# Where the last two groups' statistics, supports and results are done: three engines' order at the end of the layer stage

## The chip, the cores and the metric

The kernel runs on the eight cores of one Trainium2 chip. Each core has five engines that run their own instruction lists and wait for one another by semaphores: TensorE (PE, matmuls into PSUM banks), VectorE (DVE), ScalarE (ACT), GpSimd (POOL) and SyncE (SP, which issues DMAs). The 128 batches are split into eight slices of 16; the cores don't talk to each other. The metric is the device time of one execution in microseconds (us), which the slowest core sets. A profiled execution also gives the trace of each core; the rows here are those of the slowest, core 3.

## The reference, cut to what matters

```python
# layer 0: x is [128, 128, 256], adj [128, 128, 128]
h = relu(bn1(conv1(x)));  h = bn2(conv2(h))          # 17 taps along the nodes
x_conv = relu(h + x)
A = exp(-dist) * adj;  x_nmp = A @ relu(x @ w_msg.T + b_msg)
r = sigmoid(gi_r + gh_r);  z = sigmoid(gi_z + gh_z)   # gi from (x_conv, x_nmp), gh from x
n = tanh(gi_n + r * gh_n)
x = layernorm(x + (1 - z) * n + z * x)                # over the 256 features
# layer 1
support = x @ weight
x = layernorm(x + adj @ support + bias)
```

All of it is float32. The kernel splits each factor of a matmul into a high part (rounded to TensorE's fast format) and a low part (the rest), and adds three products: high by high, high by low, low by high.

## The kernel before, in words

A first stage transforms the rows and the taps of the convolution, a second multiplies the spectra. The layer stage, of which this is the end, works on groups of four batches (`GB` = 4, so `GROUPS` = 4 on each core); a tile of a group is 128 partitions by 512 columns, four batches side by side. The 256 features are two halves k = 0, 1 while features lie on the partitions. `steps` runs `step(g, ...)` for g = 0 to 5 on every engine, and each engine's list is written out by hand in that function: in one step stand the gates of group g (`now`), the first norm and the supports of group g - 1 (`behind`) and the second layer's end of group g - 2 (`last`). An engine takes its instructions strictly in that order, and a wait holds up all that stand behind it. SP's and POOL's lists are written in the same manner.

The change concerns steps 3, 4 and 5. In step 3 the gates of the last group are formed; its last half (k = 1) of the z gate is summed in two parts of 256 columns, part 0 for batches 0 and 1, part 1 for batches 2 and 3 (`z_parts`). ScalarE takes the tanh of each part (`z_tanh`, L1102). VectorE blends: `blend` (L1374 to L1393) forms x - n and x + n (L1381, L1382) once the candidate n is there (ScalarE, L1071), and then for each part u = 0.5 * ((z + 1) * (x - n) + (x + n)) in two instructions (L1390, L1393), with the low half of u's k = 0 between the parts (L1372). u is the row ahead of the first norm. Its high part is a copy on ScalarE (`u_high`, L1081), its low part for k = 1 a subtraction on GpSimd (L918).

Step 3 also ends group 2: VectorE forms its second layer's sums y (L1410) and their moments (L1397, L1402), GpSimd turns variances into 1 / deviation (L910, L912), and `results(2)` on VectorE (L1420 to L1426) writes the four results, ahead of `blend(1)`. SP stores them as one transfer (L835). GpSimd meanwhile forms the low part of the last group's adjacency (L898).

Step 4 is the first norm and the supports of the last group. TensorE (`last_rows`, L1770 to L1818) turns u into rows (L1745) and multiplies u by the layer's weight (L1783): supports by k = 0 first, then by k = 1 with u's high parts for both pairs of batches, and then with u's low parts for both pairs; after each pair's low parts it reports that pair (`pe_sup`). VectorE takes the statistics of the first pair (two `bn_stats`, L1397, and two `bn_aggr`, L1402), then of the second. ScalarE takes the square root of variance + eps for each pair (`deviations`, L1124), VectorE the inverse (L1433), and `shift` = -mean / deviation (L1500). ScalarE scales the supports and rounds them to their high part (`support_high`, L1110), VectorE forms the low part (`support_low`, L1456). The normed rows x2 of batches 0 and 1 come from ScalarE (L1117), those of batches 2 and 3 from VectorE (`rows_beside`, L1503), ahead of all four low parts. The square root needs another function table on ScalarE than tanh; a one-element square root behind the first part of `u_high` (L1083) has it loaded ahead of need.

In step 5 TensorE (`last_graph`) adds adj @ support for batches 0 and 1 (L1549), their rows x2 (L1827), and the same for batches 2 and 3. VectorE and ScalarE take the second norm of each (`graph_moments`, `inverse`, `last_shift`, `last_result`), and three DMAs store the last group. Of this order only the waits on the moved instructions are touched.

Of the kernel before, what the change touches and what calls it, by code (L numbers as in the profile page):

```python
# [13 lines left out]
P = 128  # L14
KT = 2
# [521 lines left out]
def products_and_layers(nc, weights, spectra, ready, work_space, free, xT, adjT, sources, products_f, out):  # L537

    with ExitStack() as ctx:
# [51 lines left out]
        rstd = sb("rstd", [P, 3, GB])  # L591
        shift = sb("shift", [P, 2, GB])
        x2 = sb("x2", [P, GB, D])
# [115 lines left out]
        for name in ("x_high", "x_low", "yf_high", "yf_low", "xc_sum", "xc", "xc_high", "xc_low", "spread", "e", "a",  # L709
# [5 lines left out]
                     "pe_yf", "conv_nodes", "pe_convT", "pe_uT", "pe_sup", "pe_out", "bl_rows", "x2_beside", "pe_rows",  # L715
                     "yshift", "res_beside", "u_low_beside"):
            S[name] = sem("q_" + name)
# [44 lines left out]
        def _(sp):  # L762
# [52 lines left out]
            def step(g, i, now, ahead, behind, last):  # L815
# [9 lines left out]
                if last:  # L825
                    for batches in (range(GB),) if behind else (range(0, 2), range(2, 3)):
                        cut = slice(batches.start, batches.stop)

                        if g - 2 == GROUPS - 1 and batches.start == 0:
                            sp.wait_ge(S["res_beside"], 2)  # L830
                        elif g - 2 == GROUPS - 1:
                            sp.wait_ge(S["res"], GB * (g - 2) + 1)
                        else:
                            sp.wait_ge(S["res"], GB * (g - 1))
                        sp.dma_start(out[bass.ts(g - 2, GB)][cut].rearrange("b n d -> n b d"), res_of(g - 2)[:, cut]).then_inc(s_out, 16)  # L835

            steps(step)

            sp.wait_ge(s_out, 16 * (GROUPS + 2))

# [98 lines left out]
        def _(act):  # L939
# [113 lines left out]
            def step(g, i, now, ahead, behind, last):  # L1053
# [19 lines left out]
                def u_high(m, k, *parts):  # L1073

                    for part, (cut, _) in enumerate(z_parts(m, k)):
                        if parts and part not in parts:
                            continue
                        act.wait_ge(S["u_done"], KT * m + k + 1 + part)

                        wait(act, S["pe_sup"], m)  # L1080
                        act.activation(up[0][:, k, cut], u[:, k, cut], ACT.Copy).then_inc(S["u_high"], 1)  # L1081
                        if (m, k, part) == (GROUPS - 1, KT - 1, 0):
                            act.activation(unread[:], eps[:, 0:1], ACT.Sqrt)  # L1083

# [11 lines left out]

                def z_tanh(k):
                    if k == 0:
                        wait(act, S["zdiff"], KT * g)
                    for part, (cut, sums) in enumerate(z_parts(g, k)):  # L1100
                        act.wait_ge(S["pe_z"], KT * g + k + 1 + part)
                        act.activation(z[:, k, cut], sums, ACT.Tanh, bias=bg[:, 1, k:k + 1], scale=0.5).then_inc(S["z_tanh"], 1)  # L1102

                def support_high():

                    for b in range(GB):
# [3 lines left out]
                        act.activation(supp[0][:, b, :], support_of(g - 1, b), ACT.Identity,  # L1110
                                       scale=rstd[:, 0, b:b + 1]).then_inc(S["sup_high"], 1)

                def last_rows():
# [60 lines left out]
                if behind and not now:  # L1174
                    u_high(g - 1, 1)
                    for batches in result_parts(g - 1):
                        deviations(0, "moments", "var", batches)
                    support_high()
                    last_rows()
                if last and not behind:  # L1180
                    last_results()
# [10 lines left out]
                if now:  # L1192
                    u_high(g, 0)
                    z_tanh(1)

            steps(step)

        @block.vector
        def _(dve):
# [156 lines left out]
            def step(g, i, now, ahead, behind, last):  # L1356
# [107 lines left out]
                if last and not behind:  # L1464
# [9 lines left out]
                                      ALU.subtract, ALU.mult).then_inc(S["res"], 1)  # L1474
                if behind:

                    for part, batches in enumerate(result_parts(g - 1)):
                        dve.wait_ge(S["pe_uT"], g + part)
                        norm_stats(0, lambda b: row_banks(now)[b // 2][:, (b % 2) * D:(b % 2 + 1) * D], "stats", "moments", g - 1, batches)
                if g == 0:  # L1480
# [5 lines left out]
                if behind:  # L1486
# [8 lines left out]
                    else:  # L1495

                        for part in range(2):
                            inverse(0, "var", "rstd", part)
                        dve.wait_ge(S["rstd"], g)
                        dve.scalar_tensor_tensor(shift[:, 0, 0:2], moments[:, 0, 0:2, 0], -1.0, rstd[:, 0, 0:2], ALU.mult, ALU.mult).then_inc(S["shift"], 1)  # L1500

                        def rows_beside(b):
                            dve.tensor_scalar(x2[:, b, :], row_banks(now)[1][:, (b - 2) * D:(b - 1) * D], moments[:, 0, b, 0:1],  # L1503
                                              rstd[:, 0, b:b + 1], ALU.subtract, ALU.mult).then_inc(S["x2_beside"], 1)

                        dve.wait_ge(S["rstd"], g + 1)
                        for b in range(2, GB):
                            rows_beside(b)
                        support_low()
                if now:  # L1510
# [18 lines left out]
                if now and not ahead:  # L1529
                    results(g - 1)  # L1530
                if ahead:
# [12 lines left out]
        def _(pe):  # L1544
# [150 lines left out]
            def step(g, i, now, ahead, behind, last):  # L1695
# [74 lines left out]
                def last_rows():  # L1770
# [32 lines left out]
                    for part, batches in enumerate(halves):  # L1803
                        pe.wait_ge(S["u_high"], KT * g + part)
                        for b in batches:
                            support(b, KT - 1, ((0, 0), (0, 1)))
                    for part, batches in enumerate(halves):
                        pe.wait_ge(S["u_low_beside"], part + 1)
# [199 lines left out]
```

## Time and profile before

| what | value |
|---|---|
| time, median of three executions | 279.51 us (279.49 to 280.5) |
| time of the profiled execution | 279.55 us |
| span of its slowest core | 277.7 us (others 275.0 to 277.7) |
| granted TensorE clock of that core | 0.996 |
| TensorE busy | 262.0 us, 94% of the span |
| VectorE busy | 202.2 us, 73% |
| ScalarE busy | 148.1 us, 53% |
| GpSimd busy | 87.3 us, 31% |
| store of a group's results | 512 KB, 2.9 us from issue to landing |

The span is the time from the first to the last instruction of a core; the execution's own time holds a little more around it. Busy shares are means over stages with different limits, so they say little of the last 20 us, where the engines take turns. For those one reads the chain of waits (which work ended last, and what released it) and each engine's timeline, with the start of an instruction, its duration and, in brackets, the idle time ahead of it and who ended that.

### The profile page before, as it was taken

To read this page: it belongs to the slowest core of one execution; us is meant where nothing else is said; L and a number is where in the kernel's file an instruction comes from. 1 tells how busy PE (TensorE), PEld (TensorE's weight loads), DVE (VectorE), ACT (ScalarE), POOL (GpSimd) and SP (SyncE) were. 2 spreads that over 40 slices of the span, in tenths; PEclk is the share of its full clock that TensorE was granted. 3 is DMA by queue.
4 is the path that set the end of the run, shared out by engine and by line. 5 is a ranking of instruction groups with operands and counts; after the bars stand their busy time and mean duration, and the time that the engine had idled before them with its cause. 6 is when DMAs were issued, how large, how long until landed. Compare 5 with 4: busy or idle time off the path is not lost.

```text
span 277.7 us, 4249 instructions; the slowest of 8 cores (275.0 to 277.7 us)
## 1 busy us (share of the span) xinstructions
PE 262.0 (94%) x1520; PEld 228.2 (82%) x1520; DVE 202.2 (73%) x440; ACT 148.1 (53%) x266; POOL 87.3 (31%) x95
## 2 busy tenths in 40 slices
PE   8698999999999999997989999999999999999972
PEld 8487999997888788875868888888887888898971
DVE  0885777843538675964864979686999859998884
ACT  2465888875347664625755542748242754233463
POOL 2236666802658354010000027100084100290420
PEclk9999999999999999999999999999999999999998
DMA  5884445003878553283310040220400300003202
GB/s 112 235 208 97 129 138 142 32 0 87 233 236 214 173 138 128 88 210 120 117 39 0 0 151 2 76 77 2 143 8 0 115 1 0 4 1 113 77 1 76
DMA packets 18697, 25.84 MB, mean 93 GB/s; under 512 B 2036, under 2 KB 11892, under 8 KB 18676
## 3 DMA queue, kind: packets, MB, share of 16 engines
q1 hardware_dynamic: 18532, 25.44, 32.1%
q8 instruction: 12, 0.20, 0.3%
q10 hardware_dynamic: 144, 0.13, 0.1%
q14 instruction: 9, 0.07, 0.1%
HBM read 19.27 MB, written 6.29 MB: 92 GB/s over the span
## 4 chain that ended last, share of the span: by engine, by line
PE 65%; DVE 15%; DMA 7%; ACT 5%; issue 4%; SPq 2%; POOL 1%; DVEq 0%; ACTq 0%; POOLq 0%
PE gl_gate L1549 22%; PE gl_gate L1587 10%; PE gl_work L1549 10%; PE gl_work L482 5%; PE gl_work L1587 4%; DMA tr_x<-xT 3%; PE gl_work L496 3%; DMA gl_spectra_in<-products_f 3%; PE gl_gate L482 2%; PE gl_gate L463 2%; PE gl_work L1631 1%; PE gl_work L463 1%; DVE gl_u L1390 1%; DVE gl_x L1493 1%; PE gl_work L1644 1%
## 5 line engine op out<-in xcount | busy, mean ns | idle before, releaser
L922 POOL TENSOR_TENSOR gl_rstd<-gl_moments,gl_eps 128x4 f32<-128x4 f32 x3 | 1.7, 556 | 84.3 <-DVE gl_moments L1402 84.3
L753 POOL TENSOR_TENSOR hf_low<-spectra,hf_high 128x512 fp32r<-128x512 f32 x14 | 19.3, 1383 | 24.6 <-ACT hf_high L943 24.6
L323 POOL TENSOR_TENSOR tr_taps_low<-tr_taps,tr_taps_high 128x512 fp32r<-128x512 f32 (+1 forms) x11 | 17.0, 1553 | 13.8 <-DVE tr_taps_high L423 13.8
L379 DVE TENSOR_TENSOR taps_spectrum_low<-gl_work,taps_spectrum_high 128x448 fp32r<-128x448 f32 x24 | 14.8, 622 | 5.7 <-ACT taps_spectrum_high L343 5.6
L1549 PE MATMUL gl_gate<-x_high,w_hh_high 128*128 128x512 f32 (+1 forms) x46 | 17.9, 389 | 0.0
L1549 PE MATMUL gl_gate<-gl_nmp_high,w_ih_high 128*128 128x512 f32 (+1 forms) x46 | 17.8, 386 | 0.0
L943 ACT ACTIVATE hf_high<-spectra 128x512 fp32r<-128x512 f32 x14 | 8.8, 631 | 16.5 <-PE gl_gate L1587 16.5
L1549 PE MATMUL gl_gate<-x_low,w_hh_high 128*128 128x512 f32 (+1 forms) x46 | 17.6, 382 | 0.0
L1549 PE MATMUL gl_gate<-x_high,w_hh_low 128*128 128x512 f32 (+1 forms) x46 | 17.5, 381 | 0.0
L1549 PE MATMUL gl_gate<-gl_nmp_high,w_ih_low 128*128 128x512 f32 (+1 forms) x46 | 17.5, 380 | 0.0
L1549 PE MATMUL gl_gate<-gl_xc_high,w_ih_low 128*128 128x512 f32 (+1 forms) x46 | 17.5, 380 | 0.0
L1549 PE MATMUL gl_gate<-gl_nmp_low,w_ih_high 128*128 128x512 f32 (+1 forms) x46 | 17.5, 380 | 0.0
L1549 PE MATMUL gl_gate<-gl_xc_low,w_ih_high 128*128 128x512 f32 (+1 forms) x46 | 17.5, 380 | 0.0
L1549 PE MATMUL gl_gate<-gl_xc_high,w_ih_high 128*128 128x512 f32 (+1 forms) x46 | 17.5, 380 | 0.0
L343 ACT ACTIVATE taps_spectrum_high<-gl_work 128x448 fp32r<-128x448 f32 x24 | 14.0, 585 | 5.3 <-PE gl_work L482 4.6
L1587 PE MATMUL gl_gate<-taps_spectrum_high,hf_high 128*128 128x512 f32 (+1 forms) x48 | 14.9, 392 | 0.0
L1587 PE MATMUL gl_gate<-taps_spectrum_low,hf_high 128*128 128x512 f32 (+1 forms) x48 | 14.8, 390 | 0.0
L1587 PE MATMUL gl_gate<-taps_spectrum_high,hf_low 128*128 128x512 f32 (+1 forms) x48 | 14.8, 390 | 0.0
L1071 ACT ACTIVATE gl_n<-gl_r,bg 128x512 f32<-128x512 f32 x8 | 5.8, 724 | 16.6 <-DVE gl_r L1366 16.6
L1059 ACT ACTIVATE gl_r<-gl_gate,bg 128x512 f32<-128x512 f32 x7 | 4.8, 686 | 15.4 <-PE gl_gate L1549 15.4
L329 POOL TENSOR_TENSOR tr_x_low<-tr_x,tr_x_high 128x512 fp32r<-128x512 f32 x8 | 10.5, 1311 | 7.0 <-ACT tr_x_high L338 7.0
L904 POOL TENSOR_TENSOR gl_x2b<-gl_x,bl 128x256 f32<-128x256 f32 x12 | 11.6, 999 | 2.2 <-DVE gl_x L1493 2.2
(338 smaller groups left out, 888.9 us busy)
## 6 DMA issues: line engine op xcount, KB each, us to landing
products_f<-yf_out SPq DMA_DIRECT2D x16, 256.0 KB, 2.8
gl_spectra_in<-products_f SPq DMA_DIRECT2D x6, 512.0 KB, 3.7
tr_taps<-taps SPq DMA_DIRECT2D x7, 384.0 KB, 4.5
tr_taps<-taps SPq DMA_DIRECT2D x8, 256.0 KB, 4.2
tr_x<-xT SPq DMA_DIRECT2D x8, 256.0 KB, 4.4
x<-xT SPq DMA_DIRECT2D x4, 512.0 KB, 4.5
w_ih_raw<-w_ihT SPq DMA_DIRECT2D x4, 384.0 KB, 4.6
out<-gl_res SPq DMA_DIRECT2D x3, 512.0 KB, 2.9
```

The costliest lines, as they stand in the source:

```text
L323: pool.tensor_tensor(taps_low_in[q % 2][:, cut], taps_in[q % 2][:, cut], taps_high_in[:, cut].bitcast(F32), ALU.subtract).then_inc(s_il, 1)
L329: pool.tensor_tensor(xp[q % 2][1][:], x[q % 2][:], xp[q % 2][0][:].bitcast(F32), ALU.subtract).then_inc(s_xl, 1)
L343: act.activation(weights_of(0, g), transformed(g), ACT.Copy).then_inc(s_th, 1)
L379: dve.tensor_tensor(weights_of(1, g), transformed(g), weights_of(0, g).bitcast(F32), ALU.subtract).then_inc(s_tl, 1)
L463: nc.tensor.matmul(to, xp[i][l][:, k, b * P:(b + 1) * P], w[r][:, k, :], start=n == 0, stop=False)
L482: mm = nc.tensor.matmul(transformed(g)[:, rows], l, r[:], start=n == 0, stop=n == len(terms) - 1)
L496: mm = nc.tensor.matmul(f_banks[k][:, b * D:(b + 1) * D], hp[i][l][:, b, k * P:(k + 1) * P], dft[r][:], start=n == 0, stop=n == 2)
L753: engine.tensor_tensor(hf[f % 2][1], spectra[:, :, 2 * f:2 * f + 2, :], hf[f % 2][0].bitcast(F32), ALU.subtract).then_inc(done, 1)
L904: pool.tensor_tensor(x2b[:, b, :], x2[:, b, :], bl1[:], ALU.add).then_inc(S["x2b"], 1)
L943: act.activation(hf[f % 2][0], spectra[:, :, 2 * f:2 * f + 2, :], ACT.Copy).then_inc(s_hh, 1)
L1549: mm = nc.tensor.matmul(out_, l, r_, start=first and j == 0, stop=last and j == len(calls) - 1)
L1587: mm = nc.tensor.matmul(bank_[:, parts], hf[f % 2][l][:, k, r_, :], weights[m][:, cut, 0:D], start=j == 0, stop=j == 5)
```

## The change

- ScalarE writes the four results of group 2 instead of VectorE: as y * (1 / deviation) + shift, with both as pointers. Two are written in step 3 between the two parts of the z tanh, two at the end of step 4. VectorE forms the shift for them in one instruction of 128 x 4 elements. SP stores the results in two transfers of two batches.
- On ScalarE the high part of u, part 0, stands between the two parts of the z tanh in step 3, and the one-element square root behind the second part.
- On VectorE the statistics of step 4 are taken for batches 0 and 1, then for batch 2, then inverse and shift of the first pair, then statistics of batch 3 and the second pair's inverse. On ScalarE the first high support stands between the two square roots.
- On VectorE the rows of batch 2 stand ahead of the low parts of supports 0 and 1, and the rows of batch 3 ahead of those of supports 2 and 3.
- On TensorE the last products of the first pair's supports (u's low part) come ahead of the second pair's.

```diff
 # SP, step 4: two stores for group 2
-                    for batches in (range(GB),) if behind else (range(0, 2), range(2, 3)):
+                    for batches in (range(GB),) if now else (range(0, 2), range(2, GB)) if behind else (range(0, 2), range(2, 3)):
...
-                            sp.wait_ge(S["res"], GB * (g - 1))
+                            sp.wait_ge(S["res"], GB * (g - 2) + batches.stop)
 # ScalarE
-                        if (m, k, part) == (GROUPS - 1, KT - 1, 0):
-                            act.activation(unread[:], eps[:, 0:1], ACT.Sqrt)
...
+                def results_beside(m, batches):
+
+                    act.wait_ge(S["yshift_beside"], 1)
+                    act.wait_ge(s_out, 16 * m)
+                    for b in batches:
+                        act.activation(res[:, b, :], y[:, b, :], ACT.Identity, bias=shift[:, 2, b:b + 1],
+                                       scale=rstd[:, 1, b:b + 1]).then_inc(S["res"], 1)
...
                 if behind and not now:
-                    u_high(g - 1, 1)
-                    for batches in result_parts(g - 1):
-                        deviations(0, "moments", "var", batches)
-                    support_high()
+                    u_high(g - 1, 1, 1)
+                    deviations(0, "moments", "var", range(0, 2))
+                    support_high(range(0, 1))
+                    deviations(0, "moments", "var", range(2, GB))
+                    support_high(range(1, 2))
+                    support_high(range(2, GB))
                     last_rows()
+                    results_beside(g - 2, range(2, GB))
...
                     u_high(g, 0)
+                if ahead:
                     z_tanh(1)
+                elif now:
+                    z_tanh(1, 0)
+                    results_beside(g - 1, range(0, 2))
+                    u_high(g, 1, 0)
+                    z_tanh(1, 1)
+                    act.activation(unread[:], eps[:, 0:1], ACT.Sqrt)
 # VectorE, step 4
-                        for part in range(2):
-                            inverse(0, "var", "rstd", part)
+                        node_moments(range(0, 2))
+                        node_moments(range(2, 3))
+                        inverse(0, "var", "rstd", 0)
                         dve.wait_ge(S["rstd"], g)
                         dve.scalar_tensor_tensor(shift[:, 0, 0:2], moments[:, 0, 0:2, 0], -1.0, rstd[:, 0, 0:2], ALU.mult, ALU.mult).then_inc(S["shift"], 1)
...
+                        node_moments(range(3, GB))
+                        inverse(0, "var", "rstd", 1)
                         dve.wait_ge(S["rstd"], g + 1)
-                        for b in range(2, GB):
-                            rows_beside(b)
-                        support_low()
+                        rows_beside(2)
+                        support_low(range(0, 2))
+                        rows_beside(3)
+                        support_low(range(2, GB))
 # VectorE, step 3
                 if now and not ahead:
-                    results(g - 1)
+                    dve.wait_ge(S["yrstd"], g)
+                    dve.scalar_tensor_tensor(shift[:, 2, :], moments[:, 1, :, 0], -1.0, rstd[:, 1, :], ALU.mult, ALU.mult).then_inc(S["yshift_beside"], 1)
 # TensorE, last_rows
                         pe.wait_ge(S["u_high"], KT * g + part)
                         for b in batches:
                             support(b, KT - 1, ((0, 0), (0, 1)))
-                    for part, batches in enumerate(halves):
                         pe.wait_ge(S["u_low_beside"], part + 1)
                         for b in batches:
                             mm = support(b, KT - 1, ((1, 0),))
```

`node_moments(batches)` holds the wait for the turned rows and the `bn_stats` and `bn_aggr` of those batches, as they stood before.

## Rows read from the trace of the kernel before

**Rows 1.** Chain of waits, last 20 us: start us, us, engine, tile, line, count.
```profile
259.37 1.95 DVE gl_res L1425 x4
...
263.84 0.43 DVE gl_u L1390
...
264.29 0.84 DVE gl_u L1393
...
269.13 0.95 PE gl_work L1549 x6
270.07 0.86 PE gl_work L1827 x4
```

**Rows 2.** Timeline of VectorE, 259 to 263 us: start, us, instruction, shapes, [idle before].
```profile
259.37 0.98 DVE L1425 TENSOR_SCALAR gl_res<-gl_y,gl_moments,gl_rstd 128x256 f32<-128x256 f32 x1
...
261.25 0.67 DVE L1381 TENSOR_TENSOR gl_u<-x,gl_n 128x512 f32<-128x512 f32 x1
...
262.89 0.43 DVE L1393 SCALAR_TENSOR_TENSOR gl_u<-gl_u,gl_n 128x256 f32<-128x256 f32 x1
```

**Rows 3.** Timeline of ScalarE, 259 to 266 us.
```profile
259.49 0.72 ACT L1071 ACTIVATE gl_n<-gl_r,bg 128x512 f32<-128x512 f32 x1 [2.31 <-DVE gl_r L1366]
...
260.85 0.48 ACT L1102 ACTIVATE gl_zg<-gl_gate,bg 128x256 f32<-128x256 f32 x1
263.01 0.48 ACT L1102 ACTIVATE gl_zg<-gl_gate,bg 128x256 f32<-128x256 f32 x1 [1.68 <-PE gl_gate L1549]
263.38 0.41 ACT L1081 ACTIVATE gl_u_high<-gl_u 128x256 fp32r<-128x256 f32 x1
263.81 1.28 ACT L1083 ACT_TABLE_LOAD   x1
...
265.21 0.40 ACT L1081 ACTIVATE gl_u_high<-gl_u 128x256 fp32r<-128x256 f32 x1
```

**Rows 4.** Timeline of GpSimd, 258 to 267 us.
```profile
258.90 1.30 POOL L898 TENSOR_TENSOR gl_xc_low<-gl_adj_o,gl_xc_high 128x512 fp32r<-128x512 f32 x1
263.87 0.98 POOL L918 TENSOR_TENSOR gl_u_low<-gl_u,gl_u_high 128x256 fp32r<-128x256 f32 x1 [3.67 <-ACT gl_u_high L1081]
265.69 0.74 POOL L918 TENSOR_TENSOR gl_u_low<-gl_u,gl_u_high 128x256 fp32r<-128x256 f32 x1 [0.84 <-ACT gl_u_high L1081]
```

**Rows 5.** Timeline of TensorE, 265 to 267 us.
```profile
265.19 0.44 PE L1745 MATMUL gl_gate<-ident,gl_u 128*128 128x128 f32 x2 [0.43 <-DVE gl_u L1393]
...
266.54 0.28 PE L1783 MATMUL gl_work<-w_low,gl_u_high 128*128 128x256 f32 x1
```

**Rows 6.** Timelines of VectorE and ScalarE, 266 to 269 us.
```profile
266.01 0.40 DVE L1397 BATCH_NORM_STATS2 gl_stats<-gl_gate 128x6 f32<-128x256 f32 x1
266.13 0.30 ACT L1124 ACTIVATE gl_rstd<-gl_moments,gl_eps 128x2 f32<-128x2 f32 x1 [0.52 <-DVE gl_moments L1402]
267.06 0.30 ACT L1124 ACTIVATE gl_rstd<-gl_moments,gl_eps 128x2 f32<-128x2 f32 x1 [0.64 <-DVE gl_moments L1402]
267.34 1.57 ACT L1110 ACTIVATE gl_sup_high<-gl_work,gl_rstd 128x256 fp32r<-128x256 f32 x4
267.47 0.14 DVE L1500 SCALAR_TENSOR_TENSOR gl_shift<-gl_moments,gl_rstd 128x2 f32<-128x2 f32 x1
267.59 1.00 DVE L1503 TENSOR_SCALAR gl_x<-gl_gate,gl_moments,gl_rstd 128x256 f32<-128x256 f32 x2
268.51 0.48 DVE L1456 SCALAR_TENSOR_TENSOR gl_sup_low<-gl_work,gl_rstd,gl_sup_high 128x256 fp32r<-128x256 f32 x1
268.78 0.59 ACT L1117 ACTIVATE gl_x<-gl_gate,gl_shift,gl_rstd 128x256 f32<-128x256 f32 x1
```

**Rows 7.** Timelines of ScalarE and VectorE, 272 to 274 us, the second norm's end.
```profile
272.06 0.30 ACT L1124 ACTIVATE gl_rstd<-gl_moments,gl_eps 128x2 f32<-128x2 f32 x1 [2.23 <-DVE gl_moments L1402]
272.12 0.43 DVE L1397 BATCH_NORM_STATS2 gl_stats<-gl_work 128x6 f32<-128x256 f32 x1
273.61 0.30 ACT L1124 ACTIVATE gl_rstd<-gl_moments,gl_eps 128x2 f32<-128x2 f32 x1
```

More of the change, by code:

```diff
@@ L591, in products_and_layers @@
         rstd = sb("rstd", [P, 3, GB])
-        shift = sb("shift", [P, 2, GB])
+        shift = sb("shift", [P, 3, GB])
         x2 = sb("x2", [P, GB, D])
@@ L715, in products_and_layers @@
                      "pe_yf", "conv_nodes", "pe_convT", "pe_uT", "pe_sup", "pe_out", "bl_rows", "x2_beside", "pe_rows",
-                     "yshift", "res_beside", "u_low_beside"):
+                     "yshift", "res_beside", "u_low_beside", "yshift_beside"):
             S[name] = sem("q_" + name)
@@ L833, in step @@
                         else:
-                            sp.wait_ge(S["res"], GB * (g - 1))
+                            sp.wait_ge(S["res"], GB * (g - 2) + batches.stop)
                         sp.dma_start(out[bass.ts(g - 2, GB)][cut].rearrange("b n d -> n b d"), res_of(g - 2)[:, cut]).then_inc(s_out, 16)
             steps(step)
-            sp.wait_ge(s_out, 16 * (GROUPS + 2))
+            sp.wait_ge(s_out, 16 * (GROUPS + 3))
         @block.gpsimd
@@ L1095, in last_adj_high, with z_tanh @@
                     act.activation(adj_parts(g)[0], adj_o[:], ACT.Copy).then_inc(S["adj_high"], 1)
-                def z_tanh(k):
+                def z_tanh(k, *parts):
                     if k == 0:
@@ L1100, in z_tanh, with support_high @@
                     for part, (cut, sums) in enumerate(z_parts(g, k)):
+                        if parts and part not in parts:
+                            continue
                         act.wait_ge(S["pe_z"], KT * g + k + 1 + part)
                         act.activation(z[:, k, cut], sums, ACT.Tanh, bias=bg[:, 1, k:k + 1], scale=0.5).then_inc(S["z_tanh"], 1)
-                def support_high():
-                    for b in range(GB):
+                def support_high(batches=range(GB)):
+                    for b in batches:
                         if b % 2 == 0:
@@ L1111, in support_high @@
                                        scale=rstd[:, 0, b:b + 1]).then_inc(S["sup_high"], 1)
+                def results_beside(m, batches):
+                    act.wait_ge(S["yshift_beside"], 1)
+                    act.wait_ge(s_out, 16 * m)
+                    for b in batches:
+                        act.activation(res[:, b, :], y[:, b, :], ACT.Identity, bias=shift[:, 2, b:b + 1],
+                                       scale=rstd[:, 1, b:b + 1]).then_inc(S["res"], 1)
                 def last_rows():
@@ L1474, in step, with node_moments @@
                                       ALU.subtract, ALU.mult).then_inc(S["res"], 1)
[L1475 to L1479, printed above, removed]
+                def node_moments(batches=range(GB)):
+                    dve.wait_ge(S["pe_uT"], g + (0 if now else batches.start // 2))
+                    norm_stats(0, lambda b: row_banks(now)[b // 2][:, (b % 2) * D:(b % 2 + 1) * D], "stats", "moments", g - 1, batches)
+                if behind and now:
+                    node_moments()
                 if g == 0:
```

## The prediction

> **What bounds the kernel now.** I read the chain of waits first, from the end backwards, then the timelines of VectorE, ScalarE, GpSimd and TensorE over the last 20 us, because every edit falls there. Until the last group's gates are nearly done the chain is mostly TensorE, and nothing of the change lies there. Behind that the reader is to see VectorE: it writes the four results of the third group (1.95 us) and only then begins the blend of the last gate half; the blend's last two steps for part 1 take 0.43 and 0.84 us, and at 269.13 TensorE takes over [rows 1]. The two steps are the same operation on the same shape, and for part 0 the second one took 0.43 [rows 2]. TensorE's part after 269.13 runs without a gap, 0.95 us of neighbour sums and then 0.86 us of residuals [rows 1]. So the time when the first low support is written (268.51 + 0.48 [rows 6]) sets the end, and the question is by how much that moment moves.
>
> **The results leave VectorE.** The first of the four took 0.98 us from 259.37 and so ended at 260.35 [rows 2]; GpSimd's subtraction beside it ended at 260.20 [rows 4]. I read that as VectorE held until GpSimd was through. In their place stands one 128x4 multiplication, which reads two tiles too and is issued at the same moment. It can end at 259.5 (its like took 0.14 [rows 6]) or, held in the same way, at 260.35. The candidate's tanh ends at 259.49 + 0.72 = 260.21 [rows 3], and the blend needs it. So the blend's first subtraction starts at 260.25 to 260.35 instead of 261.25 [rows 2]: 0.9 to 1.0 us earlier, I take 0.95. Part 0 of the blend, which ended at 262.89 + 0.43 = 263.32 [rows 2], then ends at 262.37. The z tanh that it needs ends at 260.85 + 0.48 = 261.33 [rows 3], before its third step begins (about 261.5).
>
> **Part 1 can't follow by as much.** It needs the second z tanh, which waits for TensorE and runs from 263.01 to 263.49 [rows 3]. VectorE used that only at 263.84 [rows 1], so 0.32 us is to be had here (263.52 instead of 263.84). The rest comes from the 0.84: GpSimd's low half of u, part 0, ran from 263.87 for 0.98 us, to 264.85, beside it, and the same operation alone took 0.74 [rows 4]. It is now released earlier. Part 0 done at 262.37, the copy on ScalarE from 262.43 to 262.84 (0.41 [rows 3]), GpSimd from 262.92 to 263.66, or to 263.90 if it again takes 0.98. Step 3 of part 1 ends at 263.52 + 0.42 = 263.94 or, held, 0.28 behind GpSimd (265.13 - 264.85 is what a held one needed): 263.94 or 264.18. Step 4 comes after that at 0.43 and ends at 264.40 or 264.64, before 265.13. The bounds are 0.49 and 0.73 us earlier, and if the collision stayed whole, 0.32. I take 0.73: GpSimd's nearest row without a neighbour is 0.74.
>
> **The results on ScalarE.** No row has this operation from this memory; the nearest is the Identity with bias and scale as pointers, 0.59 us for one of two [rows 6]; two cost 1.0 us if they overlap a little, as neighbours on ScalarE do, and 1.2 if not. From the plain copy (0.41 [rows 3]) upwards nothing speaks for less than 0.8. ScalarE is idle for 1.68 us ahead of the second z tanh [rows 3]. It starts at 261.33, ends at 262.35 to 262.5, and the copy of part 0 fits until 262.9: covered by 0.1 to 0.2 us. Without the cover each further tenth delays the tanh by a tenth. The second pair stands behind the x2 rows in the next stage, where ScalarE idles 2.23 us [rows 7]: 1.0 to 1.2 us in it cost nothing. Its wait for the earlier store is met by then. SP now stores in two halves; the second is issued near 270.2, and SP's next issue comes 3 us later. VectorE loses nothing by it.
>
> **The table load.** It is moved from behind the part 0 copy to behind the second z tanh. Before: 263.81 to 265.09, with the copy of part 1 at 265.21 [rows 3]. Now: 263.51 to 264.79, and the copy at 264.91 to 265.31, 0.3 earlier although its input is there at 264.40. The half microsecond it waits is hidden, since the statistics' square root, next on ScalarE, isn't due before 265.40. In the row the load starts 0.02 us after the operation ahead of it ended (263.38 + 0.41 = 263.79). The Trainium skill's page "ScalarE: Activation LUTs", section "What ACT_TABLE_LOAD costs", gives 1283 ns for the load and adds a drain of about 1380 ns, some 2.66 us for a switch. The load agrees with the trace, the drain does not show in it; an estimate by that page would put the copy at 266.3 and the end 0.4 us later than before (rival b).
>
> **Statistics and supports pair by pair.** TensorE's turn of part 1 moves from 265.19 by 0.73 to 264.46. The slots behind it are the same matmuls in another order; the sixth matmul behind the four of the lower half ended at 266.54 + 0.28 = 266.82 [rows 5], and in the new order that one completes the first pair: 266.09. VectorE's first pair of statistics gives the square root at 266.13 [rows 6] - 0.73 = 265.40. The third batch's statistics, begun at 266.01 [rows 6], begin at 265.28. What follows on VectorE now (one statistic, inverse, shift, one statistic) is just what the last group does at the end: 272.12 until the root at 273.61, 1.49 us [rows 7]. So the second root runs at 266.77, 0.29 us earlier than 267.06 [rows 6]: the reordering gives back 0.44 of the 0.73. On ScalarE the first high support now stands ahead of that root and waits for TensorE (266.09) and the first inverse: 266.1 to 266.6, 0.2 us of slack.
>
> From the root to the rows of batch 2 it was 267.59 - 267.06 = 0.53 us, in which the shift at 267.47 had its slot of 0.12 [rows 6] that is now elsewhere; I take 0.47. Rows at 267.24. Then only one batch of rows stands ahead of the first low support instead of two: half of 268.51 - 267.59 = 0.46 [rows 6]. The second high support, which it also needs, follows the root and is done near 267.5 (four took 1.57 [rows 6]). First low support at 267.70 instead of 268.51: **0.8 us earlier**, with 0.75 to 0.85 by how the shift's slot counts.
>
> What is late next: low supports 3 and 4 come after the rows of batch 3, and end near 269.4 and 269.8. TensorE wants the third after 0.95 + 0.86 us, begun at 268.33 and overlapping a little: near 269.8, then the fourth 0.4 later. ScalarE's x2 rows (0.59 each [rows 6]) end at 268.7 and 269.2, for residuals due at 269.1 and 269.5. All hidden by about 0.4 us, so the rest of the chain moves whole.
>
> **Sum.** The profiled execution took 279.55 us for a span of 277.7, 1.85 around it, which the change doesn't touch. 279.55 - 0.80 = 278.75; it lies 0.04 above the median of 279.51, so 278.7.
>
> **Rivals.** (a) The collision stays, or ScalarE's new order costs: results of over 0.65 us each push the copy, GpSimd's subtraction and the second z tanh back, or the second root waits behind the first high support. For it: the margins are 0.1 to 0.2 us. Against it: each has a row that fits. A whole collision leaves 0.32 of the 0.73; a root that waits until all supports were complete, as they were, loses 0.5. The gain is then 0.1 to 0.5: 279.2. (b) Slower: the table load stalls behind the tanh. ScalarE is held, the copy of part 1 and then the first root come late. It costs nothing up to some 0.2 us of stall (the root is late after 0.09, which is 265.40 - 265.31, and the inverse has a tenth more, as it stands behind a statistic); then inverse, shift and last statistic follow one to one, and at 1.0 us the whole gain is gone. A stall as long as the load itself (1.28 [rows 3]) costs 1.1 us and puts the end 0.3 us later than before: 279.8. Against it: 0.02 us between copy and load [rows 3]. The drain in the section of the Trainium skill named above (page "ScalarE: Activation LUTs") would be such a stall, a tenth longer. (c) The change does what it says but not for the time, since cores differ and the slowest sets it: 279.5. Against it: the work moved is the same on each core. (d) More than 0.9: only if the z tanh came earlier, which TensorE sets; nothing speaks for it.
>
> **Numbers.** Forecast (gain 0.5 to 0.9) 0.63; (a) 0.18; (b) 0.07; (c) 0.09; (d) 0.03. The range 278.1 to 279.6 takes in the forecast, (a) and most of (c), and half a microsecond for what a median of few runs moves. A measurement here tells some 0.5%, 1.4 us, from no change. The cases bound the gain at 0.9 and the loss at 0.4, so within 0.5% gets 0.88; faster 0.06 and slower 0.06 are left to what the trace didn't show me.
>
> **What would show it.** Right: the last blend's fourth step takes 0.43 and ends 0.7 before its place relative to TensorE's last gate matmul; the second z tanh still follows that matmul at once; the load begins 0.02 behind it; TensorE's first neighbour sum comes 0.8 earlier on that scale, and the tail from there on has the same length. Wrong: an 0.8 in that fourth step or the third (collision), a z tanh that starts late (results too long), a hole on ScalarE between tanh and load, or TensorE waiting for low support 3, which would mean that the rows between the low parts took the gain back.

## The result

The changed kernel takes 278.95 us (median of 12 executions) where the kernel before took 279.91 (12 beside them); the ratio is 0.9961, 95% interval 0.9942 to 0.9979. By the ratio that is 1.1 us faster with 0.5 us of uncertainty either way. One execution of each kernel (282.74 and 311.1 us) and one further down fell into a slower state of the chip and are left out of the ratios; without them the two medians are 278.86 and 279.83. A second timing of the same kernel further down gave 0.9979 (0.9953 to 1.0005).

The whole time hides what can be read exactly in the traces. The last gate matmul of the last group ends between 259.6 and 262.3 us on the eight cores of the profiled run after, between 260.2 and 263.0 before; up to there the two kernels issue the same work, except the results, their shift and one copy, none of them on TensorE. Counted from that matmul's end the cores agree to a few hundredths, up to the last operation of VectorE and ScalarE; the end of the span, which holds the last store too, still scatters by 0.1 to 0.5 us between them. So I use that clock: **t** is the time since the end of the last gate matmul. Before, TensorE's first neighbour sum (the first matmul of adj @ support) starts at t = 6.15 on all cores to within 0.01, the last operation of VectorE and ScalarE ends at 11.92 and the last instruction at 14.77 (medians of the cores); after, at 5.38, 11.15 and 13.97. The tail is 0.77 us shorter at the first sum and at the last operation, and 0.80 at the end.

The page after, for its slowest core, and the two ends of that stretch on TensorE:

```profile
span 276.3 us, 4253 instructions; the slowest of 8 cores (273.5 to 276.3 us)
...
PE 261.2 (95%) x1520; PEld 228.5 (83%) x1520; DVE 201.4 (73%) x438; ACT 150.1 (54%) x270; POOL 87.1 (32%) x95
```

```profile
262.03 0.28 PE L1573 MATMUL gl_gate<-gl_xc_high,w_ih_low 128*128 128x256 f32 x1
...
267.70 0.36 PE L1573 MATMUL gl_work<-gl_sup_high,gl_xc_high 128*128 128x256 f32 x1 [1.06 <-DVE gl_sup_low L1474]
```

t = 0 is 262.31 on this core. The chain of waits after, in the rows that answer to [rows 1]:

```profile
262.35 0.49 ACT gl_zg L1102
...
262.86 0.44 DVE gl_u L1408
...
263.32 0.42 DVE gl_u L1411
...
266.08 0.31 ACT gl_rstd L1132
...
266.62 0.54 DVE gl_x L1523
267.16 0.40 DVE gl_sup_low L1474
...
267.70 0.95 PE gl_work L1573 x6
268.64 0.86 PE gl_work L1850 x4
```

The results have left the chain. It now runs from the gate matmuls into the second z tanh, and VectorE takes that up 0.02 us later; the blend's fourth step takes 0.42 instead of 0.84. The tail on TensorE has the lengths it had: 0.95 and 0.86.

VectorE, ScalarE and GpSimd after, beside [rows 2 to 4] and [rows 6]:

```profile
258.72 0.85 DVE L1554 SCALAR_TENSOR_TENSOR gl_shift<-gl_moments,gl_rstd 128x4 f32<-128x4 f32 x1
259.59 0.69 DVE L1399 TENSOR_TENSOR gl_u<-x,gl_n 128x512 f32<-128x512 f32 x1
...
261.26 0.42 DVE L1411 SCALAR_TENSOR_TENSOR gl_u<-gl_u,gl_n 128x256 f32<-128x256 f32 x1
...
262.86 0.43 DVE L1408 SCALAR_TENSOR_TENSOR gl_u<-gl_zg,gl_u 128x256 f32<-128x256 f32 x1 [0.58 <-ACT gl_zg L1102]
...
264.62 0.40 DVE L1415 BATCH_NORM_STATS2 gl_stats<-gl_gate 128x6 f32<-128x256 f32 x1
...
265.87 0.18 DVE L1420 BATCH_NORM_AGGREGATE gl_moments<-gl_stats 128x2 f32<-128x6 f32 x1
...
267.08 0.86 DVE L1474 SCALAR_TENSOR_TENSOR gl_sup_low<-gl_work,gl_rstd,gl_sup_high 128x256 fp32r<-128x256 f32 x2
```

```profile
258.83 0.73 ACT L1071 ACTIVATE gl_n<-gl_r,bg 128x512 f32<-128x512 f32 x1 [2.30 <-DVE gl_r L1384]
...
260.57 1.09 ACT L1118 ACTIVATE gl_res<-gl_y,gl_shift,gl_rstd 128x256 f32<-128x256 f32 x2
261.71 0.42 ACT L1081 ACTIVATE gl_u_high<-gl_u 128x256 fp32r<-128x256 f32 x1
262.35 0.48 ACT L1102 ACTIVATE gl_zg<-gl_gate,bg 128x256 f32<-128x256 f32 x1 [0.22 <-PE gl_gate L1573]
262.85 1.28 ACT L1212 ACT_TABLE_LOAD   x1
264.14 0.21 ACT L1212 ACTIVATE gl_unread<-gl_eps 128x1 f32<-128x1 f32 x1
264.25 0.40 ACT L1081 ACTIVATE gl_u_high<-gl_u 128x256 fp32r<-128x256 f32 x1
264.74 0.30 ACT L1132 ACTIVATE gl_rstd<-gl_moments,gl_eps 128x2 f32<-128x2 f32 x1
265.47 0.48 ACT L1110 ACTIVATE gl_sup_high<-gl_work,gl_rstd 128x256 fp32r<-128x256 f32 x1 [0.44 <-PE gl_work L1807]
266.08 0.30 ACT L1132 ACTIVATE gl_rstd<-gl_moments,gl_eps 128x2 f32<-128x2 f32 x1
...
268.31 1.10 ACT L1118 ACTIVATE gl_res<-gl_y,gl_shift,gl_rstd 128x256 f32<-128x256 f32 x2
270.63 0.30 ACT L1132 ACTIVATE gl_rstd<-gl_moments,gl_eps 128x2 f32<-128x2 f32 x1 [1.22 <-DVE gl_moments L1420]
```

```profile
258.25 1.30 POOL L898 TENSOR_TENSOR gl_xc_low<-gl_adj_o,gl_xc_high 128x512 fp32r<-128x512 f32 x1
262.21 0.73 POOL L918 TENSOR_TENSOR gl_u_low<-gl_u,gl_u_high 128x256 fp32r<-128x256 f32 x1 [2.66 <-ACT gl_u_high L1081]
```

The reader is to see four things: the shift that replaced four results was held until GpSimd's subtraction ended (258.25 + 1.30 = 259.55, the shift at 259.57); both results and the copy fit ahead of the second z tanh with 0.22 us to spare; GpSimd is through with part 0 at 262.94, 0.08 us after the blend's third step was issued, which still took 0.43; and ScalarE idles 1.22 us behind the last two results.

### The profile page after: what moved, and what is told of

It is laid out like the page before. It is cut to its first block, busy times and chain, and to the rows that moved or that the text cites. A ratio compares the mean times of both kernels' runs of the same rounds, so it can differ in the third digit from the quotient of the medians.

```text
span 276.3 us, 4253 instructions; the slowest of 8 cores (273.5 to 276.3 us)
## 1 busy us (share of the span) xinstructions
PE 261.2 (95%) x1520; PEld 228.5 (83%) x1520; DVE 201.4 (73%) x438; ACT 150.1 (54%) x270; POOL 87.1 (32%) x95
## 4 chain that ended last, share of the span: by engine, by line
PE 65%; DVE 13%; DMA 8%; ACT 6%; issue 4%; SPq 1%; POOL 1%; DVEq 0%; ACTq 0%; POOLq 0%
PE gl_gate L1573 22%; PE gl_work L1573 11%; PE gl_gate L1611 9%; PE gl_work L482 5%; DMA x<-xT 4%; PE gl_work L1611 4%; DMA tr_x<-xT 3%; PE gl_work L496 3%; PE gl_gate L482 2%; PE gl_gate L463 2%; PE gl_work L1655 1%; PE gl_work L463 1%; DVE gl_u L1408 1%; PE gl_work L1668 1%; DVE gl_x L1512 1%
```

## The experiments

Nine kernels, each profiled once, are compared on the clock t: medians over the eight cores, which lie within 0.02 us for the first sum, and for the end within 0.1 to 0.5. Their whole times say little: t = 0 itself fell between 259.5 and 267.5 us on the cores of these runs.

| kernel | first neighbour sum, t | last instruction ends, t |
|---|---|---|
| before | 6.15 | 14.77 |
| changed | 5.38 | 13.97 |
| results on VectorE again | 6.31 | 14.89 |
| copy of part 0 behind the tanh | 5.86 | 14.44 |
| both rows ahead of the low parts | 5.83 | 14.42 |
| TensorE's order of before | 5.61 | 14.19 |
| statistics whole | 5.04 | 13.65 |
| statistics whole, TensorE's order of before | 5.13 | 13.73 |
| before with the results alone on ScalarE | 5.90 | 14.50 |
| first pair carried through | 4.66 | 13.56 |
| the same, rows of batch 3 on ScalarE | 4.66 | 13.52 |

**Results on VectorE again.** My theory was the prediction's: the results' place held the blend. The rival was that the new order of statistics, supports and rows carries the gain.

```diff
-                    results_beside(g - 2, range(2, GB))
...
-                    results_beside(g - 1, range(0, 2))
...
-                    dve.wait_ge(S["yrstd"], g)
-                    dve.scalar_tensor_tensor(shift[:, 2, :], ...)
+                    results(g - 1)
```

> The changed kernel with one thing undone: VectorE writes the third group's four results again, ahead of the last blend. All times are counted from the end of the last gate matmul, where the changed kernel's first neighbour sum starts at 5.38 us (before: 6.15). Theory (the results' place on VectorE is what held the blend): the blend's part 0 is done at 0.35 as before, the copy on ScalarE now stands ahead of the second z tanh and pushes it to about 0.75 to 1.2, GpSimd's subtraction falls on the blend again, the blend ends 0.9 later than in the changed kernel, near 2.35, and the first neighbour sum starts at 6.2 to 6.35, later than even before the change. Rival (the order of statistics, supports and rows carries the gain): at most 5.6.

Measured 6.31: worse than before the change. The rows are the slowest core's, with t = 0 at 264.22:

```profile
264.60 0.42 ACT L1081 ACTIVATE gl_u_high<-gl_u 128x256 fp32r<-128x256 f32 x1 [2.02 <-DVE gl_u L1409]
264.92 0.46 ACT L1102 ACTIVATE gl_zg<-gl_gate,bg 128x256 f32<-128x256 f32 x1
...
265.09 0.74 POOL L918 TENSOR_TENSOR gl_u_low<-gl_u,gl_u_high 128x256 fp32r<-128x256 f32 x1 [3.64 <-ACT gl_u_high L1081]
...
265.41 0.70 DVE L1406 SCALAR_TENSOR_TENSOR gl_u<-gl_zg,gl_u 128x256 f32<-128x256 f32 x1 [0.24 <-ACT gl_zg L1102]
```

The tanh starts 0.70 after the matmul, since the copy stands ahead of it and its input is late, and GpSimd falls on the third step. From the blend's end to the first sum it is 3.95 us here, as in the changed kernel, and 3.99 before: the other parts of the change can't make up for it, so the rival falls.

**The copy of part 0 behind the second z tanh.** It keeps the results on ScalarE and takes away only the earlier release of GpSimd.

```diff
-                    u_high(g, 1, 0)
                     z_tanh(1, 1)
+                    u_high(g, 1, 0)
```

> The changed kernel with the copy of u's high part, part 0, moved from ahead of the second z tanh to behind it; the results stay on ScalarE. Theory (0.42 us of the gain is a collision with GpSimd that its earlier release removes): the blend's third step still starts at 0.55, but GpSimd starts near 0.92 and the fourth step takes 0.84 to 0.95 us instead of 0.42; the first neighbour sum starts at 5.8 to 5.9. Rival (the 0.84 was something else, or the wait alone counts): the fourth step takes 0.42 and the first neighbour sum stays at 5.4.

Measured 5.86, with t = 0 at 263.35:

```profile
263.76 0.41 ACT L1081 ACTIVATE gl_u_high<-gl_u 128x256 fp32r<-128x256 f32 x1
...
264.25 0.74 POOL L918 TENSOR_TENSOR gl_u_low<-gl_u,gl_u_high 128x256 fp32r<-128x256 f32 x1 [3.66 <-ACT gl_u_high L1081]
...
264.36 0.91 DVE L1411 SCALAR_TENSOR_TENSOR gl_u<-gl_u,gl_n 128x256 f32<-128x256 f32 x1
```

The fourth step takes 0.91 instead of 0.42 and ends 0.28 behind GpSimd (265.27 and 264.99). So the 0.84 of [rows 1] was that collision, and the place of the copy is worth 0.48 of the gain.

**Results alone.** One part on the kernel before, to see whether it holds by itself.

```diff
+                    z_tanh(1, 0)
+                    results_beside(g - 1, range(0, 2))
+                    z_tanh(1, 1)
...
                     last_rows()
+                    results_beside(g - 2, range(2, GB))
...
-                    results(g - 1)
+                    dve.wait_ge(S["yrstd"], g)
+                    dve.scalar_tensor_tensor(shift[:, 2, :], ...)
```

> The kernel before with one part of the change alone: the four results on ScalarE (two between the parts of the z tanh, two at the end of step 4) and the shift for them on VectorE; copies, table load, statistics, supports and rows as before. Theory: the blend's third step starts at 0.55 instead of 0.87, but the copy of part 0 is late as before, GpSimd meets the fourth step (0.9 us), and the blend ends at 1.91 instead of 2.16. First neighbour sum 5.9 instead of 6.15, end 14.5 instead of 14.77: 0.25 of the 0.78. Rival (the results alone carry it): first neighbour sum 5.4 to 5.5.

Measured 5.90, end 14.50, with t = 0 at 263.44:

```profile
263.98 0.42 DVE L1406 SCALAR_TENSOR_TENSOR gl_u<-gl_zg,gl_u 128x256 f32<-128x256 f32 x1 [0.58 <-ACT gl_zg L1104]
...
264.33 0.74 POOL L918 TENSOR_TENSOR gl_u_low<-gl_u,gl_u_high 128x256 fp32r<-128x256 f32 x1 [3.66 <-ACT gl_u_high L1081]
264.44 0.91 DVE L1409 SCALAR_TENSOR_TENSOR gl_u<-gl_u,gl_n 128x256 f32<-128x256 f32 x1
```

The results alone give 0.25 to 0.27 us; the blend's third step starts earlier (t = 0.54) and the fourth meets GpSimd. Only together with the copy do they give all of the 0.73.

**Rows ahead again.**

```diff
                         rows_beside(2)
-                        support_low(range(0, 2))
                         rows_beside(3)
-                        support_low(range(2, GB))
+                        support_low()
```

> The changed kernel with the rows of batches 2 and 3 both ahead of all four low parts again. Theory (the rows between the low parts are worth one row operation): the first low support ends 0.46 us later, the first neighbour sum starts at 5.84, the end moves by the same 0.46. Rival (TensorE's tail waits for supports 3 and 4 anyway): the first neighbour sum moves and the end by less than 0.2.

Measured 5.83 and 14.42: both 0.45 later. One row operation ahead of the first low support costs its whole slot, since TensorE waits for nothing else.

**TensorE's order of before.**

```diff
                             support(b, KT - 1, ((0, 0), (0, 1)))
+                    for part, batches in enumerate(halves):
                         pe.wait_ge(S["u_low_beside"], part + 1)
```

> The changed kernel with TensorE's order of before: both pairs' products of the high part of u ahead of either pair's products of the low part. Theory: the first pair of supports is complete at about 3.6 instead of 3.12, the first high support on ScalarE starts at 3.64 instead of 3.16 and with it the second square root, queued behind, at about 4.02 instead of 3.77; the first neighbour sum starts at 5.63. Rival (the supports are ahead of need): unchanged, 5.38.

Measured 5.61, with t = 0 at 262.81:

```profile
266.45 0.48 ACT L1110 ACTIVATE gl_sup_high<-gl_work,gl_rstd 128x256 fp32r<-128x256 f32 x1 [0.92 <-PE gl_work L1807]
266.83 0.29 ACT L1132 ACTIVATE gl_rstd<-gl_moments,gl_eps 128x2 f32<-128x2 f32 x1
```

The high support waits 0.92 us for TensorE and the second square root is queued behind it. In the changed kernel that wait is 0.44 and ends before the root is due. The part is worth 0.23.

**Statistics whole.** The prediction had counted that taking the statistics batch by batch gives back 0.44 of what the blend gained. If so, this part of the change is a loss, and undoing it must win.

```diff
-                    support_high(range(0, 1))
                     deviations(0, "moments", "var", range(2, GB))
-                    support_high(range(1, 2))
-                    support_high(range(2, GB))
+                    support_high()
...
-                        node_moments(range(2, 3))
+                        node_moments(range(2, GB))
                         inverse(0, "var", "rstd", 0)
+                        inverse(0, "var", "rstd", 1)
...
-                        node_moments(range(3, GB))
-                        inverse(0, "var", "rstd", 1)
```

> The changed kernel with the statistics of step 4 as before: both pairs' statistics, then both square roots on ScalarE ahead of the first high support, then both inverses; the rows stay between the low parts. Counted from the end of the last gate matmul. Theory (taking the statistics batch by batch costs: the second root waits for inverse, shift and ScalarE's order): the second root comes at 3.35 instead of 3.77, the rows of batch 2 at 3.9 instead of 4.30, then the high supports are late and the first low support waits for the second of them: first neighbour sum 5.11 instead of 5.38, end 13.70 instead of 13.97. So this part of the change, undone, would gain 0.27. Rival (completing them pair by pair helps): first neighbour sum 5.6 or later.

Measured 5.04, end 13.65, with t = 0 at 264.23:

```profile
267.58 0.30 ACT L1132 ACTIVATE gl_rstd<-gl_moments,gl_eps 128x2 f32<-128x2 f32 x1 [0.64 <-DVE gl_moments L1418]
267.79 1.55 ACT L1110 ACTIVATE gl_sup_high<-gl_work,gl_rstd 128x256 fp32r<-128x256 f32 x4
...
268.64 0.88 DVE L1472 SCALAR_TENSOR_TENSOR gl_sup_low<-gl_work,gl_rstd,gl_sup_high 128x256 fp32r<-128x256 f32 x2
...
269.27 0.36 PE L1570 MATMUL gl_work<-gl_sup_high,gl_xc_high 128*128 128x256 f32 x1 [0.74 <-DVE gl_sup_low L1472]
```

The second root comes at t = 3.35 (267.58) instead of 3.77 (266.08 - 262.31), and the first low support starts 0.36 earlier than in the changed kernel (268.64 - 264.23 = 4.41, against 267.08 - 262.31 = 4.77). Completing the statistics pair by pair costs the changed kernel 0.34 us. There the second root waits for VectorE and not for the high support that stands ahead of it on ScalarE: the support ended at 265.95 (265.47 + 0.48), the last batch's moments at 266.05 (265.87 + 0.18), and the root began at 266.08.

**Both undone.** Is TensorE's order of use without the split statistics?

```diff
 # statistics whole, and
                             support(b, KT - 1, ((0, 0), (0, 1)))
+                    for part, batches in enumerate(halves):
                         pe.wait_ge(S["u_low_beside"], part + 1)
```

> The changed kernel without two of its parts: the statistics whole (as in the run that undid them) and TensorE's order of before. Theory (TensorE's order is only needed because the first high support stands ahead of the second root): the first high support starts at 3.64 instead of 3.56 in the run with whole statistics, the first neighbour sum at 5.1 instead of 5.04, end 13.7, still 0.25 ahead of the changed kernel. Rival (TensorE's order is worth its 0.23 in any company): first neighbour sum 5.27, end 13.86.

Measured 5.13, end 13.73. TensorE's order is worth 0.09 here and 0.23 in the changed kernel: most of its use there is to repair a wait that the other part made. Less of the change is 0.24 us better than all of it.

**First pair carried through.** In the changed kernel the first low support stands behind the second inverse and a row that it doesn't need.

```diff
 # ScalarE
-                    support_high(range(0, 1))
+                    support_high(range(0, 2))
                     deviations(0, "moments", "var", range(2, GB))
-                    support_high(range(1, 2))
-                    support_high(range(2, GB))
                     last_rows()
+                    support_high(range(2, GB))
 # VectorE
+                        support_low(range(0, 2))
                         inverse(0, "var", "rstd", 1)
                         dve.wait_ge(S["rstd"], g + 1)
                         rows_beside(2)
-                        support_low(range(0, 2))
                         rows_beside(3)
```

> The changed kernel with the first pair carried through: on ScalarE both high supports of the first pair, then the second root, then the first pair's rows, then the other high supports; on VectorE the first pair's low parts ahead of the second inverse, then both rows, then the other low parts. Theory (only the first pair's parts stand between the statistics and TensorE): first neighbour sum at 4.65 instead of 5.38; TensorE then waits for supports 3 and 4 (low parts at about 6.4 and 6.8), so the second norm's statistics begin at 6.9 instead of 7.23 and the end is at 13.6 instead of 13.97: half of the gain is given back. Rival (TensorE's tail runs through whatever its start): the end moves by 0.73 with it, 13.25.

Measured 4.66 at the first sum and 13.56 at the end. With t = 0 at 262.28:

```profile
268.23 0.88 DVE L1473 SCALAR_TENSOR_TENSOR gl_sup_low<-gl_work,gl_rstd,gl_sup_high 128x256 fp32r<-128x256 f32 x2
269.02 0.75 DVE L1414 BATCH_NORM_STATS2 gl_stats<-gl_work 128x6 f32<-128x256 f32 x2
```

The start of TensorE's tail gained 0.72, the end 0.41: here TensorE waits in the middle (its weight loads 0.4 us for low support 3), and the second norm's statistics, which VectorE begins at t = 6.74 instead of 7.23, stand behind VectorE's own low parts.

**And the rows of batch 3 on ScalarE.**

```diff
 # ScalarE
-                    last_rows()
+                    last_rows(range(0, 1))
                     support_high(range(2, GB))
+                    last_rows(range(1, 2))
+                    act.wait_ge(S["x2_beside"], 1)
+                    act.wait_ge(S["shift"], 2)
+                    act.activation(x2[:, 3, :], row_banks(now)[1][:, D:2 * D], ACT.Identity,
+                                   bias=shift[:, 0, 3:4], scale=rstd[:, 0, 3:4]).then_inc(S["x2"], 1)
...
 # VectorE
-                        support_low(range(0, 2))
+                        support_low(range(0, 1))
                         inverse(0, "var", "rstd", 1)
+                        support_low(range(1, 2))
                         dve.wait_ge(S["rstd"], g + 1)
+                        dve.scalar_tensor_tensor(shift[:, 0, 2:4], ...)
                         rows_beside(2)
-                        rows_beside(3)
                         support_low(range(2, GB))
...
```

> The former, with the rows of batch 3 on ScalarE too (behind those of batch 2 on VectorE, with a second shift of two elements), ScalarE in the order high supports 1 and 2, root, rows 1, high supports 3 and 4, rows 2 and 4, and the second inverse between the first two low parts. Theory (VectorE's list sets the end of the low parts): low parts 3 and 4 end near 6.0 and 6.4, the second norm's statistics begin at 6.7, the end is at 13.4 to 13.5. Rival (ScalarE becomes the bound): residual 2 or 4 is late and the end is no earlier than the former's 13.6.

Measured 13.52 at the end, 0.04 better than the former and a little short of the 13.4 to 13.5; the last operation of VectorE and ScalarE, which scatters less than the end, comes 0.05 earlier (10.69 instead of 10.74). From the timed run of this kernel, t = 0 at 263.79:

```profile
267.82 0.48 DVE L1478 SCALAR_TENSOR_TENSOR gl_sup_low<-gl_work,gl_rstd,gl_sup_high 128x256 fp32r<-128x256 f32 x1 [0.30 <-ACT gl_sup_high L1110]
...
269.82 0.30 PEld L1855 LDWEIGHTS gl_work<-gl_x,ident 128*128 128x128 f32 x2 [0.36 <-ACT gl_x L1125]
...
270.56 0.76 DVE L1419 BATCH_NORM_STATS2 gl_stats<-gl_work 128x6 f32<-128x256 f32 x2 [0.34 <-PE gl_work L1855]
```

VectorE is no longer the last: it waits 0.34 us for TensorE's residual ahead of the second norm's statistics. That residual had waited for ScalarE's row of batch 1 (TensorE's weight load stood 0.36 us for it), so part of the gain moved into a wait for ScalarE, as the rival said in part.

**Timed.** The changed kernel once more, the one with whole statistics and the last version, on one chip.

> The changed kernel itself, timed beside the two that follow. Its end, counted from the last gate matmul, is 0.78 us earlier than before, so a ratio of 0.9972 to the kernel before, if nothing ahead of that point differs. Rival (the change also moves something ahead of it): 0.9961 or lower again.

> The changed kernel with the statistics whole, timed: its end lies 1.13 us ahead of the kernel before (13.63 instead of 14.77), ratio 0.9960; 0.0012 below the changed kernel, which is less than the interval is likely to be wide.

> The version with the first pair carried through and the rows of batch 3 on ScalarE, timed: its end lies 1.27 us ahead of the kernel before (13.50 instead of 14.77), ratio 0.9955; 0.0017 below the changed kernel.

| kernel | median us | ratio to before | 95% interval | end of the tail, t |
|---|---|---|---|---|
| before | 280.91 | 1 | | 14.77 |
| changed | 280.37 | 0.9979 | 0.9953 to 1.0005 | 13.97 |
| statistics whole | 279.59 | 0.9963 | 0.9935 to 0.9990 | 13.63 |
| first pair carried through, rows of batch 3 on ScalarE | 279.22 | 0.9951 | 0.9924 to 0.9979 | 13.50 |

The times fall in the order of the tails. The intervals are too wide to part the three from one another by time alone; the tails do that. The changed kernel's two ratios, 0.9961 and 0.9979, lie on both sides of the 0.9972 that I had expected from 0.78 of 279.5, and both intervals hold it. So nothing asks for a second cause ahead of t = 0, and nothing here excludes a small one.

## Why the prediction was right, step by step

- *The results leave VectorE, 0.95 us.* Before, the blend began at 261.25 [rows 2] with t = 0 at 262.97, the end of the matmul 0.04 ahead of the tanh at 263.01 [rows 3]; after, at 259.59 with t = 0 at 262.31. That is 1.00 us earlier. The shift was held by GpSimd, the second of the two ends that I gave, and it didn't matter, since the candidate came at the same time (258.83 + 0.73 = 259.56, the shift's end at 259.57).
- *Part 1 gains 0.73, of it 0.32 a wait and the rest a collision.* The fourth step ended at t = 2.16 before and 1.43 after: 0.73. The moved copy settles that the rest was the collision. Its price was mis-sized in rival (a): I left 0.32 of the 0.73 if it stayed, and 0.24 were left (the fourth step ended at t = 1.92 with the late copy), because the held step follows GpSimd's end, and that came only 0.24 earlier: t = 1.64 there, 1.88 before (264.85 [rows 4] - 262.97). The other price in rival (a), 0.5 for a second root that waits for all supports, has no run of just that kind; the nearest, TensorE's order of before, made the root 0.25 later and cost 0.23.
- *The results on ScalarE, 1.0 to 1.2 us the pair.* 1.09 and 1.10, with 0.22 of cover for the first (I said 0.1 to 0.2).
- *The table load moves free.* It started 0.02 us behind the tanh (262.83 and 262.85) and the next operation 0.01 behind it (264.13 and 264.14). Rival (b), the slower one, would have needed a hole there. The other experiments with the load in this place show the same 0.02 and 1.28. The Trainium skill's page "ScalarE: Activation LUTs", section "What ACT_TABLE_LOAD costs", counts a drain of about 1380 ns with each switch; no row here shows one, behind a copy or behind a tanh.
- *Statistics: the second root 0.29 earlier.* 4.09 before (267.06 [rows 6] - 262.97) and 3.77 after: 0.32. The 1.49 us taken from the end of the kernel [rows 7] was 1.46 here (264.62 to 266.08).
- *First low support and the tail, 0.80.* 0.77 at the first sum, 0.80 at the end. One small term failed: I took 0.47 from the second root to the rows of batch 2, since the shift's slot had gone from there. It took 0.54 (266.08 to 266.62), against 0.53 before, so moving the shift won nothing; the root, 0.03 earlier than I said, made up for part of that. What I put as late next, low supports 3 and 4 and ScalarE's rows, stayed hidden.

The forecast was good for a reason that is easily missed: it summed the steps of the one chain with durations from rows, and so it could say of a part that it *gives back* 0.44. It stopped there. Whoever reads "gives back" should ask for that part's own sign. Undone one at a time, the rows between the low parts are worth 0.45, TensorE's order 0.23, and the split statistics -0.34. These don't add up, since each part changes what the next one waits for. In a row they do: from the blend's end to the first sum it was 3.99 us before, 3.70 with the rows between the low parts (both others undone), 3.61 with TensorE's order too, and 3.95 with the split statistics as well. That is 0.29 and 0.09 gained and 0.34 lost, 0.04 in all. I told them as one step with a sum near nothing (0.07) and didn't forecast that the change without the split is better.

The tail was forecast by its mechanism; that the whole time came out at 278.95 for 278.7 is in part luck. Over its twelve executions the kernel before has a median of 279.91, 0.40 us above that of the three I started from (279.51), and the two medians differ by 0.96 instead of 0.80, which takes 0.16 of that back.

What stays open: the 0.3 us between the first timed difference (1.1) and the tail's 0.8 lie within the interval, and no run here could tell whether they are more than that: t = 0 itself came at 261.6 us before, and at 261.1 and 262.0 in the two profiles of the changed kernel (medians of the cores).

## What to carry to other kernels

Where the whole time scatters by a per cent but the tail hardly does, count from the last event that the change can't have moved: here eight cores then agreed to hundredths, and one profile tells apart what twelve timings can't. Price each part of a change by its own sign in the chain; an order that completes things earlier can still delay the one thing that is waited for. And when work moves off the busy engine, look at what it releases: here the results gave 0.25 us by themselves, and the rest only came when the copy that releases GpSimd moved with them.

## What the runs showed of the hardware that I had not expected

In these runs a VectorE operation that reads two tiles from memory and is issued behind the start of a GpSimd subtraction was held until that ended, small or large: the 128x4 shift took 0.85 us beside it, and its like of 128x2 took 0.14 alone [rows 6]. The held 128x256 step ends 0.28 us behind GpSimd in each case: before (265.13 and 264.85), with the results on VectorE (266.11 and 265.83), with the late copy (265.27 and 264.99). In the kernel before it went the other way too: the third step had begun 0.03 us ahead of GpSimd's subtraction (263.84 [rows 1] and 263.87 [rows 4]) and took its usual 0.42, while the subtraction took 0.98 instead of 0.74. So the cost of such a collision here isn't a share of a rate; it is the time until the other's end, and it fell to nothing when GpSimd was released some 1.0 us earlier (t = -0.10 instead of 0.90). The Trainium skill's page "SBUF — State Buffer", section "SBUF: two separate sides", says that VectorE and GpSimd share one pair of ports as an exclusive lock: of a GpSimd operation and a VectorE one with two inputs from SBUF, whichever starts first has the pair for its whole instruction, and the other is blocked. These rows agree with it.
